# Six expert masks by way of device memory, and two expert inputs on GpSimd

### Which function is being tuned?

```python
router_logits = x @ Wr.T
expert_idx = argmax(softmax(router_logits, -1), -1)
inter = 0
for e in range(8):                                   # E
    mask = (expert_idx == e)[:, None]
    inter = inter + mask * gelu(x @ W1[e] + b1[e])   # W1[e]: 128 x 512
y = inter @ Wo + bo + x
out = (y - mean(y)) * rsqrt(var(y) + 1e-12) * gamma + beta
x = x + out
```

### What was edited?

The masks of experts 2 to 7 are no longer spread by TensorE. When `maskT16` is there, one transfer stores its rows 2 to 7 to device memory (6 x 512, bf16), and six transfers read one row each back, repeated over 128 partitions, into `masks` in SBUF. Experts 0 and 1 keep their mask products. GpSimd makes the inputs of experts 5 and 7, VectorE those of the others. An input waits for the products of expert e-3, by a semaphore of its own. ScalarE's copy of `hnh` for the next sequence waits until GpSimd has read the old one.

```diff
+        SPREAD = 2
+        PER_LOAD = 1
+        LOADS = (E - SPREAD) // PER_LOAD
+        POOL_EXPERTS = (5, 7)
+        with nc.sbuf_tensor("masks", [P, E - SPREAD, T], BF16) as masks:
+            pass
         probT = sb("probT", [P, 5, T])
...
+            def spread_masks():                       # SyncE, once for each feed-forward
+                sp.wait_ge(mask_copied, 1)
+                sp.sem_inc(mask_copied, -1)
+                sp.dma_start(mask_rows[:, :], maskT16[SPREAD:E, :]).then_inc(mask_stored, 16)
+                sp.wait_ge(mask_stored, 16)
+                sp.sem_inc(mask_stored, -16)
+                for i in range(LOADS):
+                    of = slice(i * PER_LOAD, (i + 1) * PER_LOAD)
+                    sp.dma_start(masks[:, of, :],
+                                 mask_rows[of, :].unsqueeze(0).to_broadcast([P, PER_LOAD, T]))\
+                        .then_inc(masks_ready[i], 16)
...
+            def expert_input(e):                      # GpSimd
+                pool.wait_ge(masks_ready[e - SPREAD], 16)
+                pool.sem_inc(masks_ready[e - SPREAD], -16)
+                pool.wait_ge(pool_expert_done, 1)
+                pool.sem_inc(pool_expert_done, -1)
+                nc.gpsimd.tensor_tensor(xm[e % 3][:, 0, :], masks[:, e - SPREAD, :], hnh.bitcast(F32), ALU.mult)
+                own(nc.gpsimd.tensor_tensor(xm[e % 3][:, 1, :], masks[:, e - SPREAD, :], hnl.bitcast(F32), ALU.mult))
+                pool.sem_inc(xm_pool, 1)
+
             def attend_side(b, first):
                 if not first:
                     power(RESULT, FFN_EPS)
+                expert_input(5)
                 power(ROUTER, LN_EPS)
+                expert_input(7)
+                pool.sem_inc(hn_free, 1)
                 split_hn()
                 add_beta(b + 1)
...
             def experts(steps, b):                    # TensorE
                 for n in range(E * NF):
                     e, i = divmod(n, NF)
-                    if n in MASK_AT:
-                        pe.wait_ge(xm_ready, 1)
-                        pe.sem_inc(xm_ready, -1)
-                        spread_mask(MASK_AT[n])
-                    if i == 0 and e >= E - 2:
-                        pe.wait_ge(xm_ready, 1)
-                        pe.sem_inc(xm_ready, -1)
+                    if i == 0:
+                        made = xm_pool if e in POOL_EXPERTS else xm_ready
+                        pe.wait_ge(made, 1)
+                        pe.sem_inc(made, -1)
...
+                    if i == NF - 1 and e + 3 < E:
+                        ins.then_inc(pool_expert_done if e + 3 in POOL_EXPERTS else expert_done, 1)
...
             def expert_inputs(lo, hi):                # VectorE
                 for e in range(lo, hi):
-                    dve.wait_ge(bc_mm, 1)
-                    dve.sem_inc(bc_mm, -1)
-                    v.tensor_tensor(xm[e % 3][:, 0, :], bank[e % 2][:, :], hnh.bitcast(F32), ALU.mult)
-                    v.tensor_tensor(xm[e % 3][:, 1, :], bank[e % 2][:, :], hnl.bitcast(F32), ALU.mult)\
-                        .then_inc(xm_ready, 1)
+                    if e in POOL_EXPERTS:
+                        continue
+                    if e < SPREAD:
+                        dve.wait_ge(bc_mm, 1)
+                        dve.sem_inc(bc_mm, -1)
+                        of = bank[e][:, :]
+                    else:
...
+                        of = masks[:, e - SPREAD, :]
+                    if e >= 3:
+                        dve.wait_ge(expert_done, 1)
+                        dve.sem_inc(expert_done, -1)
+                    v.tensor_tensor(xm[e % 3][:, 0, :], of, hnh.bitcast(F32), ALU.mult)
+                    v.tensor_tensor(xm[e % 3][:, 1, :], of, hnl.bitcast(F32), ALU.mult).then_inc(xm_ready, 1)
```

More of the change, by code:

```diff
@@ L160, in program @@
         parts = nc.dram_tensor("parts", (KEPT_PARTS, P, T), F32, kind="Internal").ap()
+        mask_rows = nc.dram_tensor("mask_rows", (E - SPREAD, T), BF16, kind="Internal").ap()
         homes = [k[:, j] for k in kept for j in range(k.shape[1])]
@@ L244, in program @@
         part_stored = [sem(f"part_stored{i}") for i in range(5)]
+        mask_copied = sem("mask_copied")
+        mask_stored = sem("mask_stored")
+        masks_ready = [sem(f"masks_ready{i}") for i in range(LOADS)]
+        expert_done = sem("expert_done")
+        pool_expert_done = sem("pool_expert_done")
+        xm_pool = sem("xm_pool")
+        hn_free = sem("hn_free")
         part_back = [sem(f"part_back{i}") for i in range(2)]
@@ L374, in _ @@
                 sp.dma_start(qk[:, i % 2, :], parts[i, :, :]).then_inc(part_back[i % 2], 16)
+            def spread_masks():
[9 more added lines that the diff above has]
+                        .then_inc(masks_ready[i], 16)
+            spread_masks()
             sp.sem_inc(res_free, 1)
             with sp.Fori(0, B - 1) as b:
+                spread_masks()
                 sp.wait_ge(res_ready, 1)
@@ L617, in _ @@
             power(RESULT, FFN_EPS)
+            for e in POOL_EXPERTS:
+                expert_input(e)
             for t in range(NT):
@@ L797, in probs_evac, with logit_exps @@
                 from_bank(xpT, bank[bank_][:, :], xp_mm, xp_read)
-            def logit_exps():
+            def logit_exps(after=None):
                 act.wait_ge(lg_ready, 1)
@@ L802, in logit_exps @@
                 activation(lg[:, :, :], lg[:, :, :], ACT.Exp).then_inc(lg_exp, 1)
+                if after:
+                    act.wait_ge(after, 1)
+                    act.sem_inc(after, -1)
                 copy(hnh, hnT).then_inc(hnh_ready, 1)
@@ L807, in mask_evac @@
                 act.sem_inc(mask_mm, -1)
-                copy(maskT16[:, :], bank[bank_][0:3 * E, :]).then_inc(mask_read, 1)
+                copy(maskT16[:, :], bank[bank_][0:3 * E, :]).then_inc(act_own, 1)
+                act.wait_ge(act_own, 1)
+                act.sem_inc(act_own, -1)
+                act.sem_inc(mask_read, 1)
+                act.sem_inc(mask_copied, 1)
             for p in range(PAIRS_ALL):
@@ L852, in side @@
                 ln_evac(6, hnT)
-                logit_exps()
+                logit_exps(hn_free)
                 gelus()
@@ L1235, in spread_mask @@
             def spread_mask(e):
-                mm(bank[e % 2][:, :], sel16[:, e, :], maskT16[0:E, :], start=True, stop=True).then_inc(bc_mm, 1)
+                mm(bank[e][:, :], sel16[:, e, :], maskT16[0:E, :], start=True, stop=True).then_inc(bc_mm, 1)
             def experts_start():
@@ L1241, in experts_start @@
                 pe.sem_inc(mask_read, -1)
-                spread_mask(0)
-                spread_mask(1)
+                for e in range(SPREAD):
+                    spread_mask(e)
                 for i in range(NF):
                     mm(bank[2 + i][:, :], b1_parts[:, tok(i)], maskT16[:, :], start=True, stop=False)
-            MASK_AT = {NF * (e - 2): e for e in range(2, E)}
             STEP_AT = {7: xprobs, 11: xout, 21: ln2, 23: logits}
@@ L1536, in expert_inputs @@
                 for e in range(lo, hi):
-                    dve.wait_ge(bc_mm, 1)
-                    dve.sem_inc(bc_mm, -1)
-                    v.tensor_tensor(xm[e % 3][:, 0, :], bank[e % 2][:, :], hnh.bitcast(F32), ALU.mult)
-                    v.tensor_tensor(xm[e % 3][:, 1, :], bank[e % 2][:, :], hnl.bitcast(F32), ALU.mult)\
-                        .then_inc(xm_ready, 1)
+                    if e in POOL_EXPERTS:
[5 more added lines that the diff above has]
+                    else:
+                        if (e - SPREAD) % PER_LOAD == 0:
+                            dve.wait_ge(masks_ready[(e - SPREAD) // PER_LOAD], 16)
+                            dve.sem_inc(masks_ready[(e - SPREAD) // PER_LOAD], -16)
+                        of = masks[:, e - SPREAD, :]
[4 more added lines that the diff above has]
+                    v.tensor_tensor(xm[e % 3][:, 1, :], of, hnl.bitcast(F32), ALU.mult).then_inc(xm_ready, 1)
             def start_result():
@@ L1590, in side_middle @@
                     dve.sem_inc(mask_mm, -1)
-                    v.tensor_copy(maskT16[:, :], side[0:3 * E, :]).then_inc(mask_read, 1)
+                    own(v.tensor_copy(maskT16[:, :], side[0:3 * E, :]))
+                    dve.sem_inc(mask_read, 1)
+                    dve.sem_inc(mask_copied, 1)
                     side_free(n)
```

### What did one profiled run look like?

The page is one execution under the profiler, slowest core; times in us unless marked ns, Lnnn a source line. Parts: engine busy times, 40 slices in busy tenths (PEclk is TensorE's granted clock), DMA queues, the critical chain, the costliest instruction groups (busy, mean ns, idle before and its releaser), DMA issues. The chain is left out here.

```text
span 583.6 us, 11278 instructions
## 1 busy us (share of the span) xinstructions
PE 559.4 (96%) x3444; PEld 384.3 (66%) x3444; DVE 451.3 (77%) x1611; ACT 362.6 (62%) x936; POOL 255.4 (44%) x378
## 2 busy tenths in 40 slices
PE   7999999999999999999999989999999999999995
PEld 6666765556656666666666656666657777877674
DVE  2899999999789999679999756468666658487543
ACT  3775797878787888887887878777751031311201
POOL 2657867433643352563344365668730111102002
PEclk9999999999999999999999999999999999999998
DMA  8200200000000000000000000012000000000000
GB/s 298 105 1 1 85 25 2 1 1 2 2 2 2 1 2 2 2 1 1 2 2 2 0 3 1 1 37 73 1 2 1 1 1 19 1 1 18 1 19 19
DMA packets 6203, 10.75 MB, mean 18 GB/s; under 512 B 841, under 2 KB 3433, under 8 KB 5890
## 3 DMA queue, kind: packets, MB, share of 16 engines
q1 hardware_dynamic: 6146, 10.05, 5.1%
HBM read 7.43 MB, written 2.62 MB: 17 GB/s over the span
## 5 line engine op out<-in xcount | busy, mean ns | idle before, releaser
L739 ACT ACTIVATE prob<-neg,low 128x384 f32<-128x384 f32 (+3 forms) x256 | 140.8, 555 | 20.8 <-DVE low L1412 20.8
L1370 DVE MATCH_REPLACE8 work<-best,work 128x131 f32<-128x131 f32 (+1 forms) x208 | 97.6, 480 | 0.0
L1362 DVE MAX8 best<-work 128x8 f32<-128x131 f32 (+1 forms) x208 | 88.9, 484 | 5.7 <-POOL work L447 4.9
L961 PE MATMUL bank<-ident,prob 128*128 128x128 f32 x640 | 86.2, 274 | 3.8 <-ACT prob L739 2.8
L744 ACT COPY probT<-bank 128x512 f32<-128x512 f32 x160 | 87.0, 586 | 3.0 <-PE bank L961 3.0
L429 POOL TENSOR_TENSOR qkl<-qk,qkh 128x512 fp32r<-128x512 f32 x64 | 82.3, 1286 | 11.8 <-POOLq L395 11.1
L961 PEld LDWEIGHTS bank<-ident,prob 128*128 128x128 f32 x640 | 73.5, 140 | 18.7 <-issue 7.2
L464 POOL CAST qkh<-qk 128x512 fp32r<-128x512 f32 x64 | 39.2, 613 | 97.0 <-ACT qk L679 97.0
L940 PE MATMUL bank<-probT,VP 128*64 128x128 f32 (+3 forms) x512 | 76.0, 439 | 0.0
L1412 DVE CUSTOM_DVE_ANT_0 neg<-bank,room 128x512 f32<-128x512 f32 (+3 forms) x128 | 56.0, 484 | 22.0 <-PE bank L928 20.3
L1412 DVE CUSTOM_DVE_ANT_0 neg<-bank,bias 128x512 f32<-128x512 f32 (+3 forms) x128 | 55.5, 481 | 9.2 <-PE bank L928 9.2
(11 more groups left out here) (220 smaller groups left out, 1134.5 us busy)
## 6 DMA issues: line engine op xcount, KB each, us to landing
w<-in_w SPq DMA_DIRECT2D x1, 2048.0 KB
parts<-probT SPq DMA_DIRECT2D x6, 256.0 KB, 2.0
qk<-parts SPq DMA_DIRECT2D x6, 256.0 KB, 2.6
x<-in_x SPq DMA_DIRECT2D x4, 256.0 KB, 6.0
w_in<-in_w_in SPq DMA_DIRECT2D x1, 1024.0 KB, 5.8
out<-bias SPq DMA_DIRECT2D x3, 256.0 KB, 2.3
w_proj<-in_w_proj SPq DMA_DIRECT2D x1, 512.0 KB
w_in<-in_w_v SPq DMA_DIRECT2D x1, 512.0 KB
```

The costliest lines, as they stand in the source:

```text
L739: activation(tile(prob[h], t), tile(neg[h], t), ACT.Exp, scale=-1.0, bias=low[h][:, t:t + 1], accum_out=total[:, t, h:h + 1]).then_inc(exp ...
L961: ins = nc.tensor.transpose(to[:, first + (t - k) * P:first + (t - k + 1) * P], prob[h][:, QOFF[t] + k * P:QOFF[t] + (k + 1) * P], ident[: ...
L1362: v.max(best[:, t, :], row).then_inc(pick_own[t], 1)
L1370: v.match_replace(row, best[:, t, :], row, MARK).then_inc(pick_own[t], 1)
```

### How long did it take before?

| | |
|---|---|
| time, median of 3 runs | 586.61 us (586.44 to 586.62) |
| profiled execution: time, span | 585.34 us, 583.6 us |
| busy of the span: PE, DVE, ACT, POOL | 559.4 (96%), 451.3 (77%), 362.6 (62%), 255.4 us (44%) |
| granted clock of TensorE, mean | 0.997 of full speed |
| mask products in the trace from 470 us on, mean of one | 24 recorded, 383 ns |
| the two multiplications of an expert's input on VectorE | 679 to 690 ns each |
| a GpSimd multiplication of 128 x 512 | 1286 ns |
| store of 256 KB to memory, load of 256 KB, issue to landing | 2.0 us, 2.6 us |

### What was predicted before the run?

TensorE was taken to set the pace in the four feed-forwards, VectorE close behind. Gains of about 2 us in the first and 0.5 in each other, some 3.5 us in all, gave 583.1 us, range 577.5 to 588.5.

### What happened to the run time?

New time over old: 1.0073, so slower.

The changed kernel takes 591.32 us (median of 22 runs, 586.86 to 598.07) where the kernel before takes 586.62 us: a ratio of 1.0073 (95% interval 1.0056 to 1.0090), so it is slower by 0.7%. The ratios here compare the means of the fast runs, and leave out the slow one of 598.07 us (mean clock of TensorE 0.976). The profiled execution took 590.39 us, with a span of 588.7 us. The runs scatter more than those of before, and the longer ones have a lower mean clock of TensorE (0.996 at 586.86 us, 0.987 at 593.35 us).

What follows compares the result with a forecast made beforehand.

Steps and rivals of the forecast that it cites:

- what the mask products cost: Between experts on TensorE: 0.64 us with a mask product against 0.23 us; 24 x 0.41 = 9.8 us at most to gain.
- the trip through memory is hidden: Masks via device memory: store 2.0 us, load 2.6 us; third expert's input wanted more than 7 us after the mask copy.
- a VectorE operation on SBUF stands still while GpSimd multiplies: VectorE operations with both inputs in SBUF stall beside GpSimd's multiplications of about 1.28 us; masks in SBUF widen this.
- one small product of 1.22 us: VectorE product begun at 502.91 in the kernel before, ending with GpSimd's multiplication; its like takes 0.19 us.
- The fifth expert's input: Two middle feed-forwards, on VectorE: estimated 2.0 us of delay, about all that four masks give back.
- VectorE's own relief: VectorE spared 1.2 us for each of two inputs; comes later and helps routing only a little.
- one collision in a feed-forward: GpSimd's two multiplications for the sixth input, just ahead of VectorE's fifth input in the middle feed-forwards; 2.0 us of delay.
- a gain of 2 us in the first feed-forward: Sum by feed-forward: about 2 us gained in the first, 0.5 in each of the other three, some 3.5 us in all.
- The way to a slower kernel: 16 GpSimd multiplications stall VectorE 1.0 us each; 12 of 16 us reach TensorE: 589 us. Chance of slower 0.26.
- The time without any stall: Whole kernel if nothing stalls: near 578 us.

### Why was the prediction wrong?

**The main cause.** GpSimd's multiplications of expert inputs hold VectorE up, TensorE then waits for VectorE, and its clock falls behind some of these waits. With six masks by way of memory and all inputs on VectorE the kernel took 581.33 us, 5.5 us less than before the change. With GpSimd's multiplications put back into a scratch tile that nobody reads it took 591.93 us, 10.6 us more. The changed kernel takes 591.32 us. In it about 3.7 us go to the fallen clock: with idle products on TensorE in its waits it took 588.44 us, and 592.11 us without them on the same chip.

**Right in kind, but too small: what the mask products cost.** The prediction put it at 0.41 us for each of 24, at most 9.8 us. In the last feed-forward of the kernel before, the first products of two experts with a mask product between them start 3.30 us apart (551.03 and 554.33), in that of the changed kernel 2.77 us (558.30 and 561.07): 0.53 us. The gap ahead of an expert's first product is 0.41 us longer with a mask product, and the next product follows it after 0.34 us instead of 0.23 us. In this last feed-forward, where no routing stands beside the experts, the change gains 2.9 us against the 6 x 0.41 = 2.5 us of the forecast. Over the whole kernel, 5.5 us come through when GpSimd keeps out of it.

**Right: the trip through memory is hidden.** The loads land in 3.2 us (median), and the third expert's input on VectorE follows the second's at once (483.80 us behind 483.20 us in the second feed-forward, with no idle time).

**Right as a mechanism: a VectorE operation on SBUF stands still while GpSimd multiplies.** The prediction read it from one small product of 1.22 us. After the change the result's scaling took 2.96 us instead of 1.13 us. The fifth expert's input was late as forecast, and TensorE waited 1.99 and 1.15 us for it in the two middle feed-forwards. The Trainium skill, "SBUF — State Buffer", section "SBUF: two separate sides", states that VectorE and GpSimd share one pair of SBUF ports under an exclusive lock held for a whole instruction. The trace agrees: four operations of about 0.28 us each were stretched by 1.8 us, beside multiplications of 1.16 and 1.23 us.

**The step that failed: "VectorE's own relief [...] comes later and helps routing only a little".** The prediction counted one collision in a feed-forward, at the sixth expert's input, and took the later part for a small gain. It expected only VectorE operations with both inputs in SBUF to be stopped, and the routing norm has one such input. But the eighth expert's input on GpSimd begins right behind the power that the routing norm waits for, so it falls on that norm in each of the first three feed-forwards, and the norm takes 2.7 us instead of 1.1 us. The relief is no relief on this path either. VectorE no longer has the sixth input to make between the moments and the norm, so it idles 1.46 us there instead of 0.26 us, waiting for GpSimd's power. TensorE waited for the normed input 2.00, 2.47 and 2.47 us, 6.9 us in all, where it had not waited before. With all inputs on VectorE and no GpSimd multiplications these waits were 0.5 us each.

**Left out of the sum: the clock.** The prediction has no term for TensorE's clock. Behind a wait of 2.00 us and one of 2.47 us the granted clock stood at half speed, with products 0.43 us apart instead of 0.23 us. Each of the two falls cost about 1.6 us.

**The sum.** Forecast was a gain of 2 us in the first feed-forward and 0.5 us in each other one, for 583.1 us. Measured in the profiled execution: 2.2 us lost up to the end of the first feed-forward, 2.5 and 3.3 us lost in the middle ones, 2.9 us gained in the last. Of the first 2.2 us, 0.3 us lie ahead of the feed-forward (the copy of its mask starts at 437.31 us instead of 437.05 us). Another 0.4 us are a wait of TensorE's first warm-up products for this copy, which now has a completion wait of its own. The way to a slower kernel was named, stalls of VectorE that reach TensorE for 589 us, but without the clock; slower had a chance of 0.26. The time without any stall was put near 578 us, where the prediction's own 9.8 us would give 576.8 us.

### What carries over to other kernels?

Work moved from VectorE to GpSimd can come back as stalls of VectorE, here 10.6 us for multiplications whose results nobody read. Look in the timeline at what VectorE does at just the moments when GpSimd would run, and count every operation on the path to TensorE that the trace shows being held up beside GpSimd, those with one SBUF tensor too. Removing TensorE's work pays only as far as the engine that feeds it keeps up, so read how far ahead each input was ready before (in the two middle feed-forwards the routing norm had 1.6 us of slack) and set that against what is taken away. A wait of two microseconds on a TensorE that had none can cost its clock as well, so price a gap with and without the fall: the same six products and logits took 2.28 us at full speed and 3.85 us behind the first fall.

### What did the runs show of the hardware?

**A VectorE operation with one SBUF tensor was held up too.** The routing norm subtracts and multiplies by values per partition and has one SBUF tensor as input, and in each of the first three feed-forwards two of its four 128 x 128 operations took 1.07 and 1.19 to 1.20 us beside GpSimd's multiplications, where its like takes 0.34 us. The Trainium skill, "VectorE: DVE Perf Modes", section "Mode 2×_2P — use both read ports for one tensor", states that such operations can read one tensor through both ports. The stretch agrees with that; whether this mode was in use, no run here shows. The kernel before already had one such case, in the self-attention:

```profile
407.38 2.17 DVE L1339 TENSOR_SCALAR late<-x,mv,rstd 128x128 f32<-128x128 f32 x4
...
407.92 1.29 POOL L429 TENSOR_TENSOR w1l<-w,w_high 128x512 fp32r<-128x512 f32 x1 [0.18 <-POOLq L395]
```

The norm took 2.17 us there instead of 1.11 us, so the stretch that the prediction missed could be read before the change.

**Operations with an input in PSUM, and statistics, were not held up.** Timeline of the first feed-forward of the changed kernel: L1602 multiplies two SBUF tensors, L1550 adds a PSUM bank to SBUF, L1378 is the statistics.

```profile
455.17 1.56 POOL L564 TENSOR_TENSOR x<-x,wide 128x512 f32<-128x512 f32 x1 [1.47 <-POOLq L640]
455.49 1.79 DVE L1602 TENSOR_TENSOR qkl<-masks,qkh 128x512 fp32r<-128x512 bf16 x1
456.69 1.62 POOL L643 TENSOR_TENSOR qkl<-masks,qkh 128x512 fp32r<-128x512 bf16 x1
457.20 0.68 DVE L1550 TENSOR_TENSOR x<-bank,x 128x512 f32<-128x512 f32 x1
458.02 0.87 DVE L1378 BATCH_NORM_STATS2 stats<-x 128x6 f32<-128x128 f32 x4
458.28 1.17 POOL L644 TENSOR_TENSOR qkl<-masks,qkh 128x512 fp32r<-128x512 bf16 x1
```

The first took 1.79 us instead of 0.68 us; the other two have the durations that they have elsewhere. What it met first was GpSimd's addition L564, which the kernel before has as well: there the multiplication read its mask from PSUM and kept 0.68 us beside it. With all inputs on VectorE and no GpSimd multiplications it still took 1.79 us, so this one stretch comes from the mask in SBUF.

**It works the other way round as well.** In the last feed-forward of the changed kernel VectorE's two multiplications started first, and GpSimd's took 2.24 us instead of 1.16 us:

```profile
564.11 0.68 DVE L1601 TENSOR_TENSOR qkl<-masks,qkh 128x512 fp32r<-128x512 bf16 x1
564.19 2.24 POOL L643 TENSOR_TENSOR qkl<-masks,qkh 128x512 fp32r<-128x512 bf16 x1 [2.26 <-POOLq L642]
564.72 0.68 DVE L1602 TENSOR_TENSOR qkl<-masks,qkh 128x512 fp32r<-128x512 bf16 x1
```

**The clock did not fall behind every wait of the same length.** A wait of 2.47 us in the second feed-forward left it at full speed, one of 2.47 us in the third did not. That fits the wide scatter of the changed kernel's times; what decides it was not tried.
